# Context squares added by a short bf16 pass, half of a normalisation moved to ScalarE, and a new load order in an alignment and feed-forward block

**Profile.** How to read it: one execution, slowest core, us unless ns; L and a number is a source line. 1 busy time by engine, 2 the same in 40 slices (tenths; PEclk the granted TensorE clock), 3 DMA queues, 4 the chain that set the end, 5 groups by cost and what they waited for, 6 DMA issues and landing times.

```text
span 486.1 us, 6710 instructions
## 1 busy us (share of the span) xinstructions
PE 384.7 (79%) x2041; PEld 200.8 (41%) x2065; DVE 404.4 (83%) x1322; ACT 307.0 (63%) x469; POOL 107.5 (22%) x102
## 2 busy tenths in 40 slices
PE   1988966953303444799789999999999989999996
PEld 1888852211101221433344444444444434444442
DVE  5899988999969998588759987667675899979983
ACT  2666775689801354567658888888878999733000
POOL 2034340000000000130079000000000295327950
PEclk9999995555555555599999999999999999999999
DMA  8994652000190000047737677200018928996624
GB/s 268 336 375 112 193 121 38 1 1 1 36 363 1 1 1 0 2 183 321 274 131 301 261 291 291 108 1 0 1 41 325 387 112 299 392 417 193 253 99 159
DMA packets 26756, 81.34 MB, mean 167 GB/s; under 512 B 8587, under 2 KB 8920, under 8 KB 19861
## 3 DMA queue, kind: packets, MB, share of 16 engines
q1 hardware_dynamic: 26728, 81.02, 45.4%
HBM read 45.25 MB, written 35.13 MB: 165 GB/s over the span
## 4 chain that ended last, share of the span: by engine, by line
PE 54%; DVE 20%; ACT 13%; DMA 6%; issue 4%; SPq 1%; POOL 1%; DVEq 0%; POOLq 0%; ACTq 0%
PE bank L1261 22%; PE bank L1322 16%; DVE big L886 4%; PE bank L1145 4%; ACT big L655 4%; PE bank L1202 3%; DMA big<-in_x 3%; DMA xq_store<-in_L_ffn_w 3%; DVE w1q_store L720 2%; DVE stats L746 2%; ACT xq_store L566 2%; DVE part L859 2%; DVE xq_store L1040 2%; PE bank L1242 2%; ACT w1q_store L587 1%
## 5 line engine op out<-in xcount | busy, mean ns | idle before, releaser
L1261 PE MATMUL bank<-xq_store,w1q_store 128*128 (+1 forms) x502 | 111.4, 379 | 1.5 <-DVE xq_store L993 0.9
L646 ACT ACTIVATE big<-bank,aff 128x512 f32<-128x512 f32 x128 | 99.1, 778 | 20.5 <-PE bank L1261 8.8
L1322 PE MATMUL bank<-w2q_store,xq_store 128*128 128x512 bf16 x438 | 96.9, 379 | 2.5 <-DVE xq_store L1040 1.8
L1010 DVE TENSOR_REDUCE hmax<-big 128x1 f32<-128x2048 f32 x30 | 68.0, 2281 | 11.8 <-ACT big L646 11.7
L655 ACT ACTIVATE big<-big,magic,qsc 128x2048 f32<-128x2048 f32 (+2 forms) x38 | 65.6, 1811 | 14.0 <-DMA big<-h_dram 10.5
L1261 PEld LDWEIGHTS bank<-xq_store,w1q_store 128*128 128x128 bf16 x512 | 49.5, 98 | 57.9 <-issue 1.1
L1322 PEld LDWEIGHTS bank<-w2q_store,xq_store 128*128 128x128 bf16 x448 | 43.6, 98 | 55.4 <-DVE xq_store L1040 3.4
L1040 DVE TENSOR_SCALAR xq_store<-big 128x2048 bf16<-128x2048 f32 (+2 forms) x38 | 48.1, 1305 | 5.4 <-ACT big L655 5.4
L1170 PE MATMUL bank<-way,walk 128*128 128x1 bf16 x91 | 17.0, 186 | 41.6 <-DVE big L886 41.5
L478 POOL TENSOR_TENSOR ctx_rows<-ctx_rows 128x512 f32<-128x512 f32 x12 | 20.5, 1739 | 131.7 <-DVE ctx_rows L1062 117.6
L1158 PE MATMUL bank<-identb,ybuf 128*128 128x128 bf16 x128 | 24.4, 294 | 20.9 <-ACT ybuf L574 19.0
(11 more groups left out here) (176 smaller groups left out, 640.0 us busy)
## 6 DMA issues: line engine op xcount, KB each, us to landing
h_dram<-big SPq DMA_DIRECT2D x16, 1024.0 KB, 3.8
big<-h_dram SPq DMA_DIRECT2D x16, 1024.0 KB, 7.8
x_dram<-big SPq DMA_DIRECT2D x8, 1024.0 KB, 3.9
big<-in_x SPq DMA_DIRECT2D x7, 1024.0 KB, 15.1
w1q_store<-x_dram SPq DMA_DIRECT2D x5, 1024.0 KB, 6.4
xq_store<-in_L_ffn_w SPq DMA_DIRECT2D x2, 2048.0 KB, 15.4
xq_store<-in_L_ffn_w SPq DMA_DIRECT2D x1, 4096.0 KB, 13.3
out<-w1q_store SPq DMA_DIRECT2D x4, 1024.0 KB, 8.2
```

What stands on the lines that cost most here:

```text
L646: a.activation(H[n % 4][:, f, :], bank[f % 6][:, :], ACT.Relu, bias=aff[:, 1, f:f + 1], scale=aff[:, 0, f:f + 1]).then_inc(hidden_ready, 1)
L1010: v.tensor_reduce(hmax[:, n * 4 + g:n * 4 + g + 1], H[n % 4][:, 4 * g:4 * g + 4, :].rearrange("p f s -> p (f s)"), AX, ALU.max).then_inc(h ...
L1261: last = t.matmul(bank[f % 6][:, :], W1[:, k, f * P:f * P + P], tokens(k), start=(k == 0), stop=(k == K - 1))
L1322: last = t.matmul(bank[4 * odd + q][:, :], HQ[:, odd, f, q * P:q * P + P], W2[:, f, :], start=(f == 0), stop=(f == NF - 1))
```

**Timings so far.**

| | before |
|---|---|
| median of runs | 490.35 us |
| the profiled execution's own time / its span | 487.89 / 486.1 us |
| busy share PE / DVE / ACT / POOL | 79% / 83% / 63% / 22% |
| mean granted TensorE clock | 0.862 |
| chain that ended last, by engine | PE 54%, DVE 20%, ACT 13%, DMA 6% |

**Computes.**

```python
aa = jnp.sum(a * a, axis=-1)[:, None]        # a: context, 77 x 512
bb = jnp.sum(b * b, axis=-1)[None, :]        # b: layernorm(x), 512 x 512
D = jnp.sqrt(jnp.maximum(aa + bb - 2.0 * (a @ b.T), 0.0))
R = _dtw_cost(D)                             # running minimum over rows and columns
i_idx, j_idx, valid = _backtrack(R, T1, T2)
x = x + zeros.at[j_idx].add(a[i_idx] * valid[:, None])
# then, with s = max / 255 over the whole tensor and per-channel steps for the weights:
h = relu(quant_linear(layernorm(x), w1, b1)); x = x + quant_linear(h, w2, b2)
```

**Change tried.** Four things are changed, all in the first stage. The four tiles of batch 0, the identity and the first half of the contexts are loaded ahead of the other constants, each with semaphores of its own, and a context load is cut into rows 0-63 and 64-76. The squared context norms of batches 1 to 7 are split by GpSimd into three bf16 parts, turned into rows by four small matmuls per half and copied by ScalarE; one bf16 pass over three rows adds them in place of the fp32 matmul. Tiles 2 and 3 of `Y` of batches 1 to 7 are written by ScalarE as x * scale + bias, where VectorE makes the bias. ScalarE's context norms, the turning of the second half of the contexts and VectorE's end of batch 1 stand at other places in their engines' order.

```diff
 @block.sync
-            for n in range(2):
-                sp.dma_start(X[:, 0, 2 * n:2 * n + 2, :], x_v[0][:, 2 * n:2 * n + 2, :]).then_inc(first_x_in[n], 16)
-            for dst, src in ((ident[:, :], identity), (ybuf[:, 0, 0:P], walk_step), (codes[:, :], codes_in),
-                             (ends[:, :], ends_in)):
-                sp.dma_start(dst, src).then_inc(consts_in, 16)
+            for q in range(Q):
+                sp.dma_start(X[:, 0, q, :], x_v[0][:, q, :]).then_inc(first_x_in[q], 16)
+            sp.dma_start(ident[:, :], identity).then_inc(ident_in, 16)
             def load_context(h):
-                sp.dma_start(ctx_rows[0:T, 4 * h:4 * h + 4, :],
-                             ctx_in[4 * h:4 * h + 4].rearrange("b i d -> i b d")).then_inc(context_in[h], 16)
+                for a, z in ((0, 64), (64, T)):
+                    sp.dma_start(ctx_rows[a:z, 4 * h:4 * h + 4, :],
+                                 ctx_in[4 * h:4 * h + 4, a:z, :].rearrange("b i d -> i b d")).then_inc(context_in[h], 16)
             load_context(0)
...
             load_x(1)
+            for dst, src in ((ybuf[:, 0, 0:P], walk_step), (codes[:, :], codes_in), (ends[:, :], ends_in)):
+                sp.dma_start(dst, src).then_inc(consts_in, 16)
             load_x(2)
             load_context(1)
             load_x(3)
 @block.gpsimd
+            def split_norms(h):
+                c = slice(4 * h, 4 * h + 4)
+                rest = norm_rest[0:T, c]
+                pool.wait_ge(context_norms, 4 * h + 4)
+                g.tensor_copy(norm_parts[0:T, 0, c], aa[0:T, c]).then_inc(norm_step, 1)
...
+            split_norms(0)
             for b in range(B - 1):
+                if b == 3:
+                    split_norms(1)
 @block.scalar
+            def shifted(p):
+                act.wait_ge(shift_ready, p + 1)
+                m = small[:, p % 2]
+                for q in (2, 3):
+                    a.activation(Y[:, p % 2, q, :], X[:, p, q, :], ID, bias=m[:, 6, q:q + 1],
+                                 scale=m[:, 5, q:q + 1]).then_inc(y_shifted, 1)
+            def rows_out(h):
+                act.wait_ge(norms_spread, h + 1)
+                a.activation(norm_rows[:, 4 * h:4 * h + 4, :].rearrange("p b t -> p (b t)"), bank[6][0:3, 0:4 * T],
+                             ID).then_inc(norm_rows_ready, 1)
...
             for b in range(B):
                 if b >= 2:
                     act.wait_ge(products_ready, b - 1)
                 for k in range(K):
                     act.wait_ge(y_turned, b * K + k + 1)
                     a.activation(YT[:, b % 2, k, :], bank[k][:, :], ID).then_inc(y_copied, 1)
-                if b == 0:
-                    root(1, 2)
+                if b % 4 == 0:
+                    if b == 0:
+                        for n in range(1, 4):
+                            context_norm(n)
+                        root(1, 2)
+                    else:
+                        rows_out(1)
+                if b == 1:
+                    rows_out(0)
+                if b + 1 < B:
+                    shifted(b + 1)
+                if b == 2:
                     context_out(1)
-                if b + 1 < B:
-                    context_norm(b + 1)
+                if b in (1, 2):
+                    context_norm(2 * b + 2)
+                    context_norm(2 * b + 3)
                 if b >= 1:
                     costs(b - 1)
                 if b + 2 < B:
                     root(b, b + 3)
 @block.vector
             def normalized(p):
                 m = small[:, p % 2]
+                after_small()
+                v.scalar_tensor_tensor(out=m[:, 6, :], in0=mv[:, p, :, 0], scalar=-1.0, in1=m[:, 5, :], op0=ALU.mult,
+                                       op1=ALU.mult).then_inc(shift_ready, 1)
                 if p >= 2:
                     dve.wait_ge(y_turned, K * (p - 1))
-                for q in range(Q):
+                for q in range(2 if p else Q):
                     v.tensor_scalar(Y[:, p % 2, q, :], X[:, p, q, :], mv[:, p, q, 0:1], m[:, 5, q:q + 1],
                                     ALU.subtract, ALU.mult).then_inc(y_ready, 1)
...
             for b in range(B + 4):
                 p = b - 1
+                if p == 1:
+                    dve.wait_ge(deviation_ready, 2)
+                    for q in range(Q):
+                        rsqrt_step(1, q)
+                    rsqrt_end(1)
+                    normalized(1)
+                    half_square(1)
                 if 1 <= b < B:
                     dve.wait_ge(x_in[b], 16)
...
-                if 1 <= p < B:
+                if 2 <= p < B:
                     normalized(p)
 @block.tensor
             def distances(b):
...
-                pe.wait_ge(context_norms, b + 1)
-                t.matmul(by_tile(d), aa[0:T, b:b + 1].broadcast_to([T, P]),
-                         ident[0:T, 0:T].unsqueeze(1).broadcast_to([T, Q, T]), start=True, stop=False)
+                if b == 0:
+                    pe.wait_ge(context_norms, 1)
+                    t.matmul(by_tile(d), aa[0:T, 0:1].broadcast_to([T, P]),
+                             ident[0:T, 0:T].unsqueeze(1).broadcast_to([T, Q, T]), start=True, stop=False)
+                else:
+                    pe.wait_ge(norm_rows_ready, b // 4 + 1)
+                    t.matmul(by_tile(d), ones, norm_rows[:, b, :].unsqueeze(1).broadcast_to([3, Q, T]), start=True, stop=False)
+            def spread_norms(h):
+                pe.wait_ge(setup_done, 8)
+                pe.wait_ge(norms_split, h + 1)
+                for j in range(4):
+                    last = t.matmul(bank[6][0:3, T * j:T * j + T], norm_parts[0:T, :, 4 * h + j], identb[0:T, 0:T], start=True,
+                                    stop=True)
+                last.then_inc(norms_spread, 1)
             turn_context(0)
             for b in range(B):
                 turn(b)
+                if b in (1, 4):
+                    spread_norms(b // 4)
                 distances(b)
-                if b == 0:
+                if b == 2:
                     turn_context(1)
```

More of the change, by code:

```diff
@@ L168, in build @@
         ctxT = F[:, 0:K * B * T].rearrange("p (k n) -> p k n", k=K)
+        o = K * B * T
+        norm_parts = F[:, o:o + 3 * B // 2].bitcast(BF16).rearrange("p (n b) -> p n b", n=3)
+        o += 3 * B // 2
+        norm_rest = F[:, o:o + B]
+        o += B
+        ones = F[0:3, o:o + P // 2].bitcast(BF16)
+        o += P // 2
+        norm_rows = F[0:3, o:o + B * T // 2].bitcast(BF16).rearrange("p (b t) -> p b t", b=B)
+        assert o + B * T // 2 <= SK * RW
         dist = [z[:, 0:4 * N4].rearrange("p (n s) -> p n s", n=4) for z in (R, M)]
@@ L207, in build @@
         context_in = [sem(f"context_in{h}") for h in range(2)]
-        first_x_in = [sem(f"first_x_in{n}") for n in range(2)]
+        first_x_in = [sem(f"first_x_in{n}") for n in range(Q)]
+        ident_in = sem("ident_in")
+        norm_step = sem("norm_step")
+        norms_split = sem("norms_split")
+        norms_spread = sem("norms_spread")
+        norm_rows_ready = sem("norm_rows_ready")
         x_in = [sem(f"x_in{b}") for b in range(B)]
@@ L222, in build @@
         y_ready = sem("y_ready")
+        shift_ready = sem("shift_ready")
+        y_shifted = sem("y_shifted")
         y_turned = sem("y_turned")
@@ L441, in _ @@
                 g.memset(skew[n][:, :, T:SK], 0.0).then_inc(setup_done, 1)
-            pool.wait_ge(consts_in, 64)
+            g.memset(ones, 1.0).then_inc(setup_done, 1)
+            pool.wait_ge(ident_in, 16)
             g.tensor_copy(identb[:, :], ident[:, :]).then_inc(setup_done, 1)
+            pool.wait_ge(consts_in, 48)
             g.tensor_copy(walk[:, :], ybuf[:, 0, 0:P]).then_inc(setup_done, 1)
-            pool.wait_ge(setup_done, 7)
+            pool.wait_ge(setup_done, 8)
+            def split_norms(h):
[3 more added lines that the diff above has]
+                g.tensor_copy(norm_parts[0:T, 0, c], aa[0:T, c]).then_inc(norm_step, 1)
+                pool.wait_ge(norm_step, 4 * h + 1)
+                g.tensor_tensor(rest, aa[0:T, c], norm_parts[0:T, 0, c], ALU.subtract).then_inc(norm_step, 1)
+                pool.wait_ge(norm_step, 4 * h + 2)
+                g.tensor_copy(norm_parts[0:T, 1, c], rest).then_inc(norm_step, 1)
+                pool.wait_ge(norm_step, 4 * h + 3)
+                g.tensor_tensor(rest, rest, norm_parts[0:T, 1, c], ALU.subtract).then_inc(norm_step, 1)
+                pool.wait_ge(norm_step, 4 * h + 4)
+                g.tensor_copy(norm_parts[0:T, 2, c], rest).then_inc(norms_split, 1)
+            split_norms(0)
             for b in range(B - 1):
+                if b == 3:
+                    split_norms(1)
                 t = dist[b % 2]
@@ L508, in context_norm @@
                 if b % 4 == 0:
-                    act.wait_ge(context_in[b // 4], 16)
+                    act.wait_ge(context_in[b // 4], 32)
```

(32 more changed lines are left out.)

**After the run.** Run time went up by 2.9%.

The changed kernel takes 503.84 us (median of 4 runs, 502.57 to 505.1) against 489.42 us for the kernel before on the same chip: a ratio of 1.0287, 95% interval 1.0229 to 1.0344. It is 14.4 us slower. It lies 0.8 us above the forecast range of 489 to 503, and the slowdown is over twice the 6.6 us that were forecast.

What follows compares the result with a forecast made beforehand. VectorE was taken to bound the stretch, with a new ScalarE chain setting the period: 26.0 + 4 x 7.65 + 1.5 + 2.9 = 61.0 instead of 53.8 us, less 0.6, about 6.6 later. Forecast 497.0 us, range 489.0 to 503.0.

Steps and rivals of the forecast that it cites:

- the 6.6 us that were forecast: Whole kernel: normalisation of batch 6 starts 7.2 us later, 0.6 is given back, about 6.6 us reach the end.
- ScalarE's order makes a new chain: First stage: halves run ahead of the costs whose root VectorE awaits; period 7.65 us a batch instead of 6.98.
- 3.0 us from bias to root and 4.65 from there to the next normalisation: Parts of the 7.65 us period: ScalarE's activations, Relus, root and handoffs 3.0; VectorE's work 4.45 plus 0.2 new operation.
- two iterations pay 1.5 and 2.9 us more for context work: Same chain: two context norms (1.5 us) in the first; two norms and second-half context copies (1.4) in the next.
- the x loads still gate the statistics of batch 3: Start of the first stage: batch 3 still waits for its x loads; the sum begins at 26.0 us.
- a shorter tail gives back 0.6 us: End of the first stage: no context norm before the last costs, with TensorE's shorter norm pass, gives back 0.6 us.
- The clock was named as a risk: TensorE, first stage: longer gaps could lower its clock, full there before; named for the slower side, without size or own chance.
- all of it reaches the end: After the first stage: cost table, dynamic programme and weight scaling follow the last costs, so about 6.6 us reach the end.

**Why the prediction was wrong in its size.**

The main cause of the 14.4 us is that the change hung new work in front of what other engines wait for on ScalarE, which runs in order. Before, VectorE waited 1.9 us in all for the root of the costs; after, 22.8 us. Three pieces do it, and they overlap:

- Half of y ahead of the costs. With this piece alone in the kernel before, the kernel took 495.74 us, 6.6 more than before; with the same piece (and the context norm beside it) behind the costs it took 486.22 us, 2.7 less. So 9.5 us hang on the order of the same instructions. The Trainium skill, PSUM — Partial Sum Buffer, section "Engine vs sequencer instructions", calls the queues of ScalarE, VectorE and GpSimd "strict FIFO"; these two runs agree, since nothing overtook the halves.
- The second half of the contexts, turned and copied in the round of batch 2 ahead of the costs of batch 1. Put back into round 0 it gave 4.1 us in the changed kernel, and 7.2 us in one whose tiles were all normalised on VectorE.
- The norm rows, a path over GpSimd, TensorE and ScalarE that must end before TensorE may start a group of products. With the fp32 pass put back the kernel took 497.51 us, 6.3 less than the changed one. TensorE waited 3.2 us for the first rows, and the products behind them took 6.86 us instead of 3.7, at half clock.

The parts undone singly give 4.6 (costs ahead of the halves), -0.7 (all tiles on VectorE), 4.1 and 6.3 us. They do not add up to shares: where one wait goes, the next stands close behind it.

The gaps that these waits open on TensorE make them longer, since its clock falls behind them. Point by point:

- The forecast that ScalarE's order makes a new chain, from the bias over ScalarE's half and the costs to VectorE, longer than VectorE's own work: right. The chain was forecast at 7.65 us a batch; between batches 4 and 5 it measured 7.33, between 5 and 6, where the second norm rows stand in it, 8.20, and with only the half moved in the kernel before, where a context norm stands in it each time, 7.93.
- Its terms, 3.0 us from bias to root and 4.65 from there to the next normalisation: between batches 4 and 5 they were 3.15 and 4.2, with only the half moved 3.8, 0.6 of it the context norm, and 4.2. The two activations took 1.52 us, not 1.28. One term was too short and the other too long, so that the period came out close is in part luck.
- The forecast that two iterations pay 1.5 and 2.9 us more for context work: the first lasted 8.54 us against 9.15 in the sum. The second was a large miss, 13.63 us against 10.55. ScalarE waited for the transposes of batch 2 and then 2.36 us for the turned contexts, because the products of batch 1 and these transposes ran at half clock (6.86 and 3.62 us instead of 3.7 and 1.9). An estimate from these figures: at full clock the contexts are turned when ScalarE has done its half, 3.9 us earlier, and the stretch is about 9.8 us. With the fp32 pass put back, where the products of batch 1 ended 2.4 us earlier, it was 10.14.
- The forecast that the x loads still gate the statistics of batch 3, so that the normalisation of batch 2 begins at 26.0 us: this failed. It began at 28.14. Three context norms had been put ahead of the root that batch 1 needs, and batch 1's end ahead of the statistics of batch 2: VectorE waited 2.84 us for that root at 19.03 us. Of the 2.1 us some 1.2 belong to this execution: in three executions of kernels with the same VectorE work up to there it began at 26.8 to 26.9, and TensorE got the contexts at 9.58 to 10.09 us where here it was 10.74.
- The forecast that a shorter tail gives back 0.6 us: this failed. Between batches 6 and 7 it took 10.54 us, where it was 4.99 before. The second norm rows let TensorE idle, the products of batch 4 took 7.1 us at half clock, and ScalarE, after 5.13 us of waiting for TensorE, got to its copies and the next half only at 67 to 70 us. By the same kind of estimate 3.9 us of this go with the clock; with the fp32 pass put back the clock was full there and the stretch took 6.64 us.
- The clock was named as a risk and had no price in the sum. Three times TensorE came out of a stretch with under 1 us of work in 3 and was granted 0.50; the three slow groups of products took 3.2, 2.6 and 3.4 us more than the 3.69 of full clock, 9 us of TensorE time. How much of this reached the end no run settles. The two estimates make it about 8 us of the profiled execution. With the fp32 pass put back one execution was granted 0.860 in the mean and took 494.66 us, the three others 0.841 to 0.845 and 497.05 to 498.19. Filler matmuls put into the gaps kept the clock up in part, but stood in the way of real work, and the kernel took 507.6 us. The Trainium skill, TensorE: Matmul & The Clock Gate, Part 1: The HAM clock gate, has "the default state is throttled, and activity releases the throttle"; the trace agrees, with 0.50 behind the idle stretch ahead of 27 us and full clock again for the products at 38 us (3.80 us).
- The forecast that all of it reaches the end: right. The last products started 16.9 us later and the span grew by 17.0.

The step that failed is thus the size of the new waits: all were priced on ScalarE and VectorE alone, with TensorE as an engine that always has slack and full clock. It was forecast 6.6 us of delay and the profile shows 16.9 in the stage; of the 10.3 us between them 2.1 came at the start, 2.7 in the rounds up to batch 6, and the rest in the tail. In the two stretches that missed most ScalarE waited for TensorE at half clock. (The medians lie 14.4 us apart, the two profiled executions 17.0.)

What stays open: the loads (the identity and the contexts ahead of the other constants) were never run alone, nor were the early norms. With the contexts turned in round 0 and all four tiles on VectorE the kernel took 497.36 us, still 8.5 more than before; the share of the rows in this is known only from the changed kernel (6.3 us). No run held the clock up without putting work in the way, so its share is an estimate.

**What to carry to other kernels.**

Work that is moved to an engine with room to spare must be placed behind what the busiest engine waits for there: the same two activations, with the context norm beside them, gained 2.7 us behind the costs and lost 6.6 ahead of them. A shorter operation is worth little if its operand now comes over three engines: the bf16 pass took 0.3 us instead of 0.7 and made TensorE wait 3.2. Where a wait opens gaps on TensorE, add to the sum what its next group takes at the lower clock, and ask who waits for that group.

**What the runs showed of the hardware.**

After a gap of 3.2 us in TensorE's work the next group of fp32 products took 6.9 us instead of 3.7; with the fp32 pass put back the gap directly ahead was 1.2 us and the group still took 5.6, as the clock fell inside it; with the contexts turned in round 0 the gap was 1.5 us and the group took 3.8. Matmuls of 512 bf16 columns put between the real work held the granted clock at 1.00 from 25 us on, until a wait of 4.19 us without them, after which it was 0.50 again. Two normalisations of 128 x 512 took 1.52 us on ScalarE and 1.00 on VectorE beside it. VectorE's four took 1.9 us before where GpSimd stood still and 2.43 where GpSimd's first operation on the costs ran beside them: one of the four then took 1.07 us instead of 0.54.
